# Value products before the maxima's score products in each unit of the last layer's tensor program

## What was changed

In every unit, the value products are placed ahead of the maxima's score products in TensorE's program; scores stay first and the transposes of a finished half stay last. No instruction is added or taken out, and the other engines' programs are as they were.

```diff
         def unit(u):
             if 0 <= u < plan.units:
                 scores(u)
-            if 0 <= u + plan.lead < plan.units:
-                max_scores(u + plan.lead)
             k = (u - 3) % 2
             if 0 <= u - 3 - k < plan.units:
                 values(u - 3 - k, k)
+            if 0 <= u + plan.lead < plan.units:
+                max_scores(u + plan.lead)
             i = plan.out(u)
```

## The program it belongs to

```python
q = (x @ Wq + bq).reshape(B, T, 16, 8)   # k, v alike
scores = einsum('bqhd,bkhd->bhqk', q, k) * 8 ** -0.5
probs = softmax(scores, axis=-1)         # full, not causal
attn = einsum('bhqk,bkhd->bqhd', probs, v).reshape(B, T, 128) @ Wo
# the block with experts: layer norm, one of 4 experts per token, layer norm
```

## The kernel as it stood

| what | value |
|---|---|
| median of 3 runs | 4778.85 us (4773.45 to 4785.76) |
| the profiled execution's own time | 4766.99 us |
| its span | 4765.2 us |
| mean granted clock of TensorE | 0.891 |
| PE busy | 3905.4 us (82%) |
| DVE busy | 3180.1 us (67%) |
| ACT busy | 2805.4 us (59%) |
| chain that ended last | PE 54%, DVE 21%, ACT 6%, issue 6%, POOL 6% |

### Profiler output for the unedited kernel

How to read it: one execution, slowest core, us unless ns; L and a number is a source line. 1 busy time by engine, 2 the same in 40 slices (tenths; PEclk the granted TensorE clock), 3 DMA queues, 4 the chain that set the end, 5 groups by cost and what they waited for, 6 DMA issues and landing times.

```text
span 4765.2 us, 92764 instructions
## 1 busy us (share of the span) xinstructions
PE 3905.4 (82%) x37240; PEld 1626.8 (34%) x37240; DVE 3180.1 (67%) x4646; ACT 2805.4 (59%) x5448; POOL 1146.8 (24%) x1376
## 2 busy tenths in 40 slices
PE   4888967787788777765998898989999999898982
PEld 1434443343344445441223232323222222233232
DVE  4777634445534377726986876867879999787932
ACT  2667732322312355522976677777989988777771
POOL 3212011000100023321141524342211122242413
PEclk7999988888988887866999998989999999899996
DMA  2222101100100000001122323132102110313212
GB/s 80 60 60 52 18 16 23 22 8 16 23 1 1 8 1 1 1 18 48 49 76 63 82 51 82 51 82 51 49 15 49 49 48 17 102 40 104 50 53 94
DMA packets 141121, 204.39 MB, mean 43 GB/s; under 512 B 51906, under 2 KB 88770, under 8 KB 140436
## 3 DMA queue, kind: packets, MB, share of 16 engines
q1 hardware_dynamic: 123924, 137.97, 11.9%
q0 software_dynamic: 16768, 60.49, 4.4%
HBM read 123.34 MB, written 64.68 MB: 39 GB/s over the span
## 4 chain that ended last, share of the span: by engine, by line
PE 54%; DVE 21%; ACT 6%; issue 6%; POOL 6%; DMA 4%; SPq 2%; POOLq 0%; DVEq 0%; ACTq 0%
PE ps L1170 11%; DVE stream_max_pieces L1370 9%; PE ps L1143 7%; PE ps L1155 5%; PE ps L598 3%; PE ps L1940 3%; PE ps L1256 2%; PE ps L240 2%; PE ps L1264 2%; PE ps L557 2%; PE ps L2631 1%; DVE mamba_conv_sum L2926 1%; ACT stream_probs L1282 1%; DMA stream_slots<-stream_slots_dram 1%; SPq L874 1%
## 5 line engine op out<-in xcount | busy, mean ns | idle before, releaser
L1370 DVE TENSOR_REDUCE stream_max_pieces<-ps 128x2 f32<-128x1024 f32 x1536 | 1794.4, 1215 | 383.8 <-PE ps L1155 376.3
L1282 ACT ACTIVATE stream_probs<-ps 128x512 f32<-128x512 f32 x3072 | 1654.8, 600 | 332.5 <-PE ps L1143 310.4
L1170 PE MATMUL ps<-stream_probs,stream_v 128*16 128x256 f32 x12288 | 986.2, 394 | 31.7 <-issue 30.2
L1155 PE MATMUL ps<-stream_k_stack,stream_q_stack 48*128 48x512 bf16 x3072 | 659.7, 396 | 107.6 <-DVE stream_max_pieces L1370 75.0
L1143 PE MATMUL ps<-stream_q_stack,stream_k_stack 51*128 51x512 bf16 x3072 | 678.6, 396 | 25.9 <-ACT stream_probs L1282 9.5
L737 DVE TENSOR_REDUCE alibi_max_pieces<-ps 128x2 f32<-128x1024 f32 (+3 forms) x384 | 355.1, 951 | 140.8 <-PE ps L582 131.6
L678 ACT ACTIVATE alibi_probs<-ps 128x512 f32<-128x512 f32 (+3 forms) x768 | 334.1, 493 | 178.1 <-PE ps L563 143.4
L1170 PEld LDWEIGHTS ps<-stream_probs,stream_v 128*16 128x16 f32 x12288 | 203.8, 95 | 671.9 <-issue 389.5
L1143 PEld LDWEIGHTS ps<-stream_q_stack,stream_k_stack 51*128 51x128 bf16 x3072 | 181.3, 93 | 674.2 <-ACT stream_probs L1282 503.6
L362 POOL CAST stream_negmax_parts<-stream_negmax_t 128x32 bf16<-128x32 f32 x96 | 20.2, 210 | 1082.8 <-DVE stream_negmax_t L1359 1068.8
L1888 PE MATMUL ps<-delta_w_delta,ident 128*128 128x512 f32 x400 | 214.1, 666 | 64.0 <-DVE delta_branch_means L2262 28.3
(11 more groups left out here) (441 smaller groups left out, 5477.4 us busy)
## 6 DMA issues: line engine op xcount, KB each, us to landing
stream_q_terms_dram<-stream_q_parts SPq DMA_DIRECT2D x72, 256.0 KB
stream_k_terms_dram<-stream_k_parts SPq DMA_DIRECT2D x72, 256.0 KB
stream_q_stack<-stream_q_terms_dram SPq DMA_DIRECT2D x96, 192.0 KB, 4.6
stream_k_stack<-stream_k_terms_dram SPq DMA_DIRECT2D x96, 192.0 KB, 5.0
delta_v_shifted<-delta_v_padded SPq DMA_DIRECT2D x64, 158.0 KB, 3.5
alibi_q_terms_dram<-alibi_q_parts SPq DMA_DIRECT2D x24, 256.0 KB
alibi_k_terms_dram<-alibi_k_parts SPq DMA_DIRECT2D x24, 256.0 KB
alibi_q_stack<-alibi_q_terms_dram SPq DMA_DIRECT2D x32, 192.0 KB
```

The lines of the kernel that those rows point to most:

```text
L1155: ins = e.matmul(c.ps[:, mbank(key) + r, :], qs[R, buf, pair, qt * P:(qt + 1) * P], ks[R, buf, pair, kh * 512:kh * 512 + 512], start=True, ...
L1170: ins = e.matmul(c.ps[32 * j:32 * j + 16, 7, Q], v[:, b % 2, kt, GH * g + j, :], pr[:, (u + j // 2) % RP, j % 2, Q], start=(n == 0 and k = ...
L1282: e.activation(pr[:, u % RP, r, :], c.ps[:, ebank(key), :], ACT.Exp, scale=SCALE).then_inc(s_ed, 1)
L1370: e.tensor_reduce(mx[:, j % 2, kh, 4 * pair + qt % 4, :], c.ps[:, mbank(key):mbank(key) + 2, :], AXX, ALU.max).then_inc(s_md, 1)
```

## Measured

Run time went up by 1.6%.

| what | before | after |
|---|---|---|
| median | 4778.28 us (10 runs, 4766.85 to 4796.26) | 4853.76 us (9 runs, 4836.84 to 4865.96) |
| ratio, 95% interval | | 1.0156 [1.0136, 1.0175] |
| span of the profiled execution | 4765.2 us | 4846.5 us |
| first to last score product of the 1536 units | 2403.6 us | 2475.4 us |
| PE, DVE, ACT busy | 3905.4, 3180.1, 2805.4 us | 3958.9, 3183.3, 2805.8 us |

A forecast was written before the change was run, and what follows sets the result against it. The prediction took TensorE and VectorE as nearly tied where the change acts. To the 4778.28 us before it added about 11 us, half of at most 24 us at the copy's wait, forecasting 4790 us, 8 in 10 between 4765 and 4818.

The forecast's parts named there:

- TensorE and VectorE are nearly tied: On the chain where the change acts, a unit takes TensorE 1.13 us and VectorE's one reduction 1.215 us on average.
- in most units nothing changes: In the repeating units, both orders are the same ring of work, with the values moved past one maxima product.
- the values reach the copy's wait 0.25 us sooner: First values after each half: they wait that much longer, maxima's scores come behind; at most 24 us of TensorE time.
- the idle time before the values: TensorE's 31.7 us before value products, 0.33 us per half over 96 halves, estimated as the wait for ScalarE's copy.
- about half of this loss would be absorbed: Of at most 24 us at the copy's wait, part is absorbed where VectorE or ScalarE sets the pace; 11 us counted.
- a wait for a bank in either ring holds the same amount of work behind it: Order of scores, values and maxima on TensorE: either order is the same ring, so most units should not change.
- The way to a faster kernel: Ready values fill TensorE's waits at the maxima's scores; half of 75.0 us won gives 4741 us; faster by over 0.3%: 0.15.

## Looking back

### Why the prediction missed

The kernel was forecast at 4790 us and took 4853.8 us, 75 us more than before. In what follows a half is the 16 units that fill one accumulator; its fourth unit holds the first value products behind the copy of the last accumulator, its sixth the transposes of that copy. The ring of maxima is the two pairs of banks that the maxima's score products, the transposes and a few products of the neighbouring passes take in turn.

The main cause of the 75 us: with the values ahead, VectorE's input for the row maxima comes one group of value products later in each unit, and where one half follows on the other TensorE loses time at two waits. The larger loss is at the wait of the half's transposes for a bank of the ring of maxima: the sixth units take 43.1 us more in sum over the halves. With the transposes alone put ahead of that unit's maxima product, in TensorE's order and in VectorE's, the kernel fell from 4853.8 to 4811.9 us. The smaller one is at the wait for the accumulator copy: the fourth units take 22.4 us more in sum. Seen from VectorE it is the same loss. In the halves without other work VectorE was busy 18.86 of 18.89 us before and 18.92 of 19.57 us after: it had no time to spare, and it fell idle once behind each of the two waits (0.22 and 0.40 us).

- That TensorE and VectorE are nearly tied held. The prediction set 1.13 us of TensorE against 1.215 us of VectorE, the duration of one reduction; reductions that follow on each other begin 1.14 us apart and TensorE's units 1.11 us, so the tie is closer, with VectorE just ahead.
- That in most units nothing changes held: in a half without other work fourteen units of sixteen keep their 1.09 to 1.13 us, 15.58 us together before and 15.57 us after.
- That the values reach the copy's wait 0.25 us sooner and the maxima's scores then come behind it held in mechanism and size. It was called 24 us at most; the fourth unit grew by 0.24 us in a half without other work and by 22.4 us in sum.
- That the idle time before the values was this wait held: 0.42 us of it stands in the timeline before.
- That about half of this loss would be absorbed, leaving 11 us, failed: 22.4 us came. The discount rested on VectorE or ScalarE setting the pace in places. VectorE does set it in the halves without other work, and the 0.24 us came through in full there, since what TensorE loses here VectorE loses too: its next input comes 1.35 us later (into the half: 4.93 us against 3.58 us) and it falls idle.
- The step that failed outright is "a wait for a bank in either ring holds the same amount of work behind it". That is true of the repeating unit and false where something else takes a slot of the ring. The transposes of a finished half, the output projection and the second expert products take a slot each. Before, two groups of value products lay between the transposes and the maxima product whose reduction they wait for, 2.00 us from start to start; after the change one group does, 1.38 us, and the product, its reduction and the release need 1.84 us. The prediction had no term for it; it measured 0.45 us a half, 43.1 us in sum.
- The way to a faster kernel, values filling TensorE's waits for VectorE at the maxima's scores, did almost nothing: between 2600 and 4600 us those waits went from 49.2 to 42.0 us, and 16.5 us ahead of the transposes and 13.2 us ahead of expert products (4.4 us in the kernel before) came instead. In a ring that repeats, work moved ahead of one wait is missing ahead of the next.

The two losses are also not independent. In the kernel before with the new order in the fourth unit of each half alone, where the values wait for the copy, a half without other work lost 0.91 us, at both waits, and the kernel took 4819.2 us. In the changed kernel with the old order put back in the fifth unit alone, the one ahead of the transposes' unit, nothing came back (4850.8 us, the half still 19.57 us), since the reduction before it was late. And with the old order put back in the fourth and the fifth unit, 4821.2 us and 0.37 us of the half remained; by the trace the place in the unit at which VectorE gets its input is set by the other fourteen.

What stays open: 20 to 25 us of the 75 remained when the transposes stood ahead of the maxima's scores and the fourth unit had the old order (4799.3 us against 4779.2 us; ratio 1.0052, interval 1.0024 to 1.008). Such a half still took 0.22 us more than before, and the sums over all halves put 13.3 us in the fourth units and 7.9 us in the sixth, but no run takes them away. Nor was it tried what sets the loss in the 64 halves with other work: there the whole change costs 0.77 us each on average, more than the 0.68 us of a half without, while the new order in the fourth unit alone costs 0.25 us, less than the 0.91 us.

The Trainium skill, "PSUM — Partial Sum Buffer", section "Engine vs sequencer instructions", states that matmuls start and complete in program order. The trace agrees: the maxima's scores that need nothing from the copy wait behind the values that do, until 3451.83 us. The Trainium skill, "PSUM — Partial Sum Buffer", section "Specifications (TRN2)", gives 8 banks per partition. This kernel has three for the scores, four for the maxima and one for the accumulator, so a third slot of maxima would have to be taken from another ring. No run here tried it.

### What to carry to other kernels

When two groups of a repeating unit change places on an engine that takes its instructions in order, the steady unit can stay as it is, as it did here; count instead, for every instruction outside the pattern that uses the same ring of buffers, how much work lies between it and the last product whose consumer it waits for, before and after. Put work that waits for nothing inside a wait that is known, here the copy of an accumulator, and behind it only what nobody needs soon. Look too at which engine has no idle time in the repeating stretch: here it was VectorE, and each delay that reached its input lengthened the half. If two engines are tied, don't count on a delay that both see being absorbed, and undoing the order in the one place where the wait shows needn't give it back.

### What the runs showed that was not expected

- Putting one product of sixteen behind a wait cost a half 0.91 us, more than doing it in all sixteen units (0.68 us): back in the old order the next maxima products wait for their bank once more, and the seventh unit takes 1.36 us where it takes 1.12 us in the kernel before and 1.10 us with the new order throughout.
- Halves without other work repeat to 0.01 us over a whole execution (18.89 us before, 19.57 us after, 31 of each), while the runs of one kernel spread over 30 us. Differences of 0.1 us a half, 10 us in all, are read from the trace and not from the times.
